# Differential attention with a mixture of experts: another memory layout for queries and keys

**Profiler page.** How to read it: one execution, slowest core, us unless ns; L and a number is a source line. 1 busy time by engine, 2 the same in 40 slices (tenths; PEclk the granted TensorE clock), 3 DMA queues, 4 the chain that set the end, 5 groups by cost and what they waited for, 6 DMA issues and landing times. The chain is left out here.

```text
span 5259.7 us, 117838 instructions
## 1 busy us (share of the span) xinstructions
PE 4960.7 (94%) x36176; PEld 3781.3 (72%) x36176; DVE 3657.9 (70%) x7302; ACT 3394.0 (65%) x4858; POOL 2756.0 (52%) x2779
## 2 busy tenths in 40 slices
PE   5877876999999999999999999999999999999998
PEld 4655654777777777777777777777776899998776
DVE  3322226999999999999999999999998422222115
ACT  2212215999999999999999999999998311111111
POOL 2121114778777877778777877787776000000110
PEclk8888887999999999999999999999999999998999
DMA  5433432211211211211211121121121201002977
GB/s 195 140 123 128 141 119 77 46 43 42 57 44 41 58 43 42 57 41 44 53 46 43 42 57 44 41 58 43 42 57 31 86 36 36 36 34 93 279 236 265
DMA packets 401199, 412.74 MB, mean 78 GB/s; under 512 B 105715, under 2 KB 313587, under 8 KB 395008
## 3 DMA queue, kind: packets, MB, share of 16 engines
q1 hardware_dynamic: 363776, 365.65, 24.3%
q0 software_dynamic: 16256, 21.30, 1.5%
q10 hardware_dynamic: 21120, 25.17, 1.4%
HBM read 281.50 MB, written 160.71 MB: 84 GB/s over the span
## 5 line engine op out<-in xcount | busy, mean ns | idle before, releaser
L720 ACT ACTIVATE attend_p<-attend_p,attend_nmax 128x2048 f32<-128x2048 f32 x1024 | 2057.3, 2009 | 199.8 <-DVE attend_p L754 199.8
L650 PE MATMUL attend_p_t<-attend_ident,attend_p 128*128 128x128 f32 x8192 | 1655.0, 279 | 9.1 <-ACT attend_aT L714 2.3
L628 PE MATMUL attend_p_s<-attend_k,attend_q 128*128 (+1 forms) x4096 | 1462.8, 438 | 35.8 <-DMA attend_q<-qd 33.6
L650 PEld LDWEIGHTS attend_p_t<-attend_ident,attend_p 128*128 128x128 f32 x8192 | 1061.1, 140 | 489.0 <-ACT attend_aT L714 238.2
L754 DVE TENSOR_SCALAR_CACHE_REDUCE attend_p<-attend_p_s,attend_low 128x1024 f32<-128x1024 f32 x1024 | 1303.9, 1273 | 60.8 <-PE attend_p_s L628 60.4
L754 DVE TENSOR_SCALAR_CACHE_REDUCE attend_p<-attend_p_s 128x1024 f32<-128x1024 f32 x1024 | 1243.7, 1215 | 61.0 <-PE attend_p_s L628 61.0
L653 PE MATMUL attend_p_t<-attend_ident,attend_p 128*128 128x128 f32 x4608 | 1068.5, 273 | 0.0
L714 ACT ACTIVATE attend_aT<-attend_p_t 128x512 f32<-128x512 f32 x1664 | 938.6, 589 | 68.1 <-PE attend_p_t L653 66.4
L830 POOL TENSOR_TENSOR attend_p<-attend_p,attend_coef 128x1024 f32<-128x1024 f32 x512 | 968.6, 1892 | 0.0
L829 POOL TENSOR_TENSOR attend_p<-attend_p 128x512 f32<-128x512 f32 x512 | 783.4, 1530 | 40.1
L628 PEld LDWEIGHTS attend_p_s<-attend_k,attend_q 128*128 128x128 f32 x4096 | 621.5, 192 | 95.0 <-DVE attend_p L754 58.4
(11 more groups left out here) (169 smaller groups left out, 6782.7 us busy)
## 6 DMA issues: line engine op xcount, KB each, us to landing
attend_k<-kd SPq DMA_DIRECT2D x128, 512.0 KB, 8.0
attend_q<-qd SPq DMA_DIRECT2D x1024, 64.0 KB, 2.3
experts_ewg<-in_wge SPq DMA_DIRECT2D x32, 704.0 KB, 6.1
experts_ewu<-in_wue SPq DMA_DIRECT2D x32, 704.0 KB, 7.4
qd<-project_hi SPq DMA_DIRECT2D x64, 256.0 KB
qd<-project_lo SPq DMA_DIRECT2D x64, 256.0 KB
kd<-project_hi SPq DMA_DIRECT2D x64, 256.0 KB
kd<-project_lo SPq DMA_DIRECT2D x64, 256.0 KB
```

Of the source, the lines that this page charges most:

```text
L628: last = pe.matmul(p_s[n % 2][:, c * 512:(c + 1) * 512], q[t][:, n // 2, :], k[:, bass.ds((i // BPB) % 2, 1), n // 2, at:at + 512].rearran ...
L650: last = pe.matmul(p_t[n % 2][:, c, :], p[t][0][:, at:at + P], ident[:, :], start=True, stop=added, is_transpose=True)
L720: act.activation(p[t][m][:, :], p[t][m][:, :], ACT.Exp, bias=nmax[:, t, m:m + 1], scale=-1.0, accum_out=sums[:, t, m:m + 1]).then_inc(expd, 1)
```

**Old kernel.**

| what | value |
|---|---|
| median of 3 runs | 5255.65 us |
| the profiled execution's own time | 5261.32 us |
| its span in the profile | 5259.7 us |
| mean granted TensorE clock over the span | 0.967 |
| TensorE matmul busy | 4960.7 us (94%) |
| VectorE / ScalarE / GpSimd busy | 3657.9 / 3394.0 / 2756.0 us |
| stores to `qd` and `kd` | 256, 256 KB each |
| loads of `q` | 1024, 64 KB each, median 2.3 us to landing |
| loads of `k` | 128, 512 KB each, median 8.0 us to landing |
| first load of `q` / last | 821.4 us / 4022.9 us |

**Reference program.**

```python
xn = _layernorm(x)
q1, k1, q2, k2, v = (heads(xn @ w.T) for w in (q1_w, k1_w, q2_w, k2_w, v_w))
attn1 = softmax(einsum('bhqd,bhkd->bhqk', q1, k1) / sqrt(32))
attn2 = softmax(einsum('bhqd,bhkd->bhqk', q2, k2) / sqrt(32))
attn = merge(einsum('bhqk,bhkd->bhqd', attn1 - lam * attn2, v)) @ o_w.T
out = x + attn + moe(xn)      # shared expert, and top 4 of 32 experts
```

**Patch.** Both DRAM tensors get the part (high or low) as outermost dimension, then one dimension of batch, head and feature, then the projection (1 or 2), then the token. A group's store goes to 128 equally spaced rows of 2 KB. A query tile's load, before one of 64 partitions (both parts), becomes two of 32 partitions, so there are four instead of two for a tile; the semaphore counts follow.

```diff
 # project, sync engine
-                            if m % 2 == 0:
-                                dst = qd[bass.ds(b, 1), 4 * ft:4 * ft + 4, bass.ds(c, 1), part * DH:(part + 1) * DH, m // 2, :]
-                                dst = dst.rearrange("b h c d t -> (b c h) d t")
-                            else:
-                                dst = kd[bass.ds(b, 1), 4 * ft:4 * ft + 4, part * DH:(part + 1) * DH, m // 2, bass.ds(c * BLK, BLK)]
-                                dst = dst.rearrange("b h d t -> (b h) d t")
+                            dst = (qd, kd)[m % 2][part, bass.ds(b * (H * DH) + ft * P, P), m // 2, bass.ds(c * BLK, BLK)]
                             sp.dma_start(dst, src).then_inc(out_slot[n % SLOTS], 16)
 # attend, sync engine
-                                             kd[bass.ds(new_head, 1), part * DH:(part + 1) * DH, :, :].rearrange("o p m t -> (o p) m t"))\
-                                  .then_inc(k_in, 16)
+                                             kd[part, bass.ds(new_head * DH, DH), :, :]).then_inc(k_in, 16)
                     for dup in range(2):
-                        sp.dma_start(q[t][dup * 64:dup * 64 + 64, :, :].bitcast(F32),
-                                     qd[bass.ds(i, 1), :, :, t * P:(t + 1) * P].rearrange("o p m t -> (o p) m t")).then_inc(q_in[t], 16)
+                        for part in range(2):
+                            r = dup * 64 + part * DH
+                            sp.dma_start(q[t][r:r + DH, :, :].bitcast(F32),
+                                         qd[part, bass.ds(g * DH, DH), :, bass.ds(c * BLK + t * P, P)]).then_inc(q_in[t], 16)
 # attend, tensor engine
-                    pe.wait_ge(q_in[t], i * 32 + 32)
+                    pe.wait_ge(q_in[t], i * 64 + 64)
 # build
-    qd = dram("qd", [B, H, BPB, 2 * DH, 2, BLK])
-    kd = dram("kd", [B, H, 2 * DH, 2, S])
+    qd = dram("qd", [2, B * H * DH, 2, S])
+    kd = dram("kd", [2, B * H * DH, 2, S])
```

More of the change, by code:

```diff
@@ L570, in _, with loads @@
         def _(sp):
-            def loads(i, new_head=None, v_head=None):
+            def loads(g, c, new_head=None, v_head=None):
+                i = g * BPB + c
                 for t in range(TPB):
@@ L602, in _ @@
             sp.dma_start(lamb[:, :], lam.broadcast_to([P, H])).then_inc(lam_in, 16)
-            loads(0, new_head=0, v_head=0)
-            for i in range(1, BPB):
-                loads(i)
+            loads(0, 0, new_head=0, v_head=0)
+            for c in range(1, BPB):
+                loads(0, c)
             with sp.Fori(1, HEADS) as g:
-                loads(g * BPB, new_head=g)
-                loads(g * BPB + 1, v_head=g)
+                loads(g, 0, new_head=g)
+                loads(g, 1, v_head=g)
                 with sp.Fori(2, BPB) as c:
-                    loads(g * BPB + c)
+                    loads(g, c)
             for n in range(PAIRS - 5, PAIRS):
@@ L1391, in build @@
     project(nc, x, (wq1, wk1, wq2, wk2, wv), wr, xe, xnt_d, qd, kd, vd, gate_d)
-    attend(nc, qd.rearrange("b h c p m t -> (b h c) p m t"), kd.rearrange("b h p m t -> (b h) p m t"),
-           vd.rearrange("b h p t d -> (b h) p t d"), lam, od.rearrange("(b c t p) (h d) -> b c t p h d", b=B, c=BPB, t=TPB, h=H))
+    attend(nc, qd, kd, vd.rearrange("b h p t d -> (b h) p t d"), lam, od.rearrange("(b c t p) (h d) -> b c t p h d", b=B, c=BPB, t=TPB, h=H))
     shared(nc, xnt_d, gate_d, wsg, wsu, wsd, acc)
```

**Forecast.** The prediction took the stores to bound the projection at 97 us a block; 64 us of work plus 5 us of gaps saves 28 us eight times, 224 us, less 10 us, about 214 us: 5042 us, range 4985 to 5120.

**After the run.** New time over old: 0.9469, so faster.

| | before | after |
|---|---|---|
| time, median of 4 runs | 5257.59 us | 4979.01 us |
| ratio, 95% interval | | 0.9469 (0.9451 to 0.9487) |
| span of the profiled execution | 5259.7 us | 4977.3 us |
| first load of `q` (end of projection) | 821.4 us | 539.0 us |
| last load of `q` minus first (attention) | 3201.5 us | 3204.0 us |

Of the 282.4 us between the two spans, 821.4 - 539.0 = 282.4 us lie ahead of the first query load. Attention is 2.5 us longer and all that follows 2.5 us shorter.

What follows compares the result with a forecast made beforehand.

Steps and rivals of the forecast that it cites:

- The stores bound the projection, because they used four of sixteen engines: Projection, eight blocks of 97 us: stores move 86 of 128 GB/s on about four engines; 128 rows should spread over all sixteen.
- A store's transfer, near 3 us, falls below 1.5 us: Projection stores: with one dimension of 128 rows over sixteen engines, a transfer falls from near 3 us to below 1.5 us.
- 64 us of TensorE work in a block, by a clock that rises: Projection block: TensorE work of 73 us at the granted clock, 59 us at full clock, taken as 64 us.
- 5 us of gaps left around the transposes: Projection block: 5 us of TensorE gaps remain around the transposes, added to 64 us of work for 69 us a block.
- 10 us taken off because the weights hold up the first block: First projection block: weights hold it up as before, so 10 us come off the 224 us saving, leaving about 214 us.
- Attention: 0 to +10 us for the doubled query loads: Attention: four query loads at 0.55 us need 2.2 us of the sync engine per 6.3 us row tile; 0 to +10 us.
- The rival: the 2 KB rows hold the stores and nothing is saved: Projection stores held by 2 KB rows, nothing saved; doubled query loads cost attention half a per cent: 5272 us; slower 0.03.

**Why the prediction was right in direction and short in size.**

**The cause of the gain is the number of DMA engines that carry a store of q or k.** The old destination had 4 heads as its outermost dimension and ran on four engines; one dimension of 128 rows runs on sixteen. With the new layout but one unused row after every 32, so that a store was 4 groups of 32 rows again (4 x 32), the kernel took 5257.84 us, the time of before; with one after every 64 (2 x 64) it took 5896.41 us, in a single run; with one after every 16 (8 x 16) its projection was 11 us longer than the changed kernel's. The median issue of the high parts' stores to `qd` was 4.79, 2.24, 0.98 and 0.34 us with 2 x 64, 4 x 32, 8 x 16 and the undivided 128 rows. The number of 2 KB packets in flight at once, counted from the recorded traces between 100 and 500 us, was most often 2, 4, 8 and 16 in the same order, and 4 in the kernel before. With the old layout and each store cut into four of 32 rows, the kernel took 5098.8 us, although it issues four times as many stores.

This is what the Trainium skill states in "DMA: Bandwidth & Descriptors", section "Why a DMA increments its semaphore by 16 and not by 1": the number of engines is the largest up to 16 that divides the slowest dimension, other than those of size 1, of both access patterns. By that rule the four shapes run on 2, 4, 8 and 16 engines, and the traces agree, in the packets in flight and in the rates of a full queue: 52 GB/s at 2 x 64, 102 GB/s at 4 heads of 32 rows, 193 GB/s at 8 x 16.

The prediction's steps, one by one:

- **The stores bound the projection, because they used four of sixteen engines.** Right. It was read from the stores' part of the DMA share, about a quarter (0.24), from ScalarE's 489 us of waiting for them, and from an issue of 2.24 us where the shortest took 0.54 us. In the changed kernel ScalarE did not wait for a store at all.
- **A store's transfer, near 3 us, falls below 1.5 us.** Right: in the full queue of the kernel before a store took 2.56 us, and in the changed kernel a store whose packets stand alone took 0.85 us from the first to the last. The 2.1 us from issue to landing are more than this transfer.
- **64 us of TensorE work in a block, by a clock that rises.** Nearly right: 62.3 us. Busy time times clock over 100 to 500 us of the kernel before, 305.70 of 400 us at 0.85, gives 63.5 us for its block of 97.8 us.
- **5 us of gaps left around the transposes.** This step failed: from 100 to 500 us none were left. In the kernel before, these were the waits of TensorE in that stretch (total us, times, longest us), the transposes being the first two, and the longest one of VectorE:

```profile
PE project_p_turn L246 <- ACT project_xnT L323: 29.8, 4, 8.0
PE project_p_turn L246 <- DVE project_xn L397: 13.5, 4, 4.1
PE project_p_proj L63 <- DVE project_lo L455: 51.5, 32, 5.2
DVE project_lo L455 <- ACT project_hi L342: 225.8, 54, 8.2
```

TensorE waited there for ScalarE and for VectorE, VectorE waited 225.8 us for ScalarE, and ScalarE was held by the stores. One cause stood behind both kinds of wait: the same two waits for the transposes measured 29.5 and 19.3 us in the kernel with stores of 4 x 32, and there were none in the kernels with 8 x 16 and with 128 rows. Gaps and work together were put at 69 us and measured 62.3 us, which over eight blocks is 54 us: 40 from the gaps, 14 from the work.

- **10 us taken off because the weights hold up the first block.** This failed too. The cast of the routing indices, which comes once a block, came first at 51.5 us before and at 52.7 us after, so what the weights hold up lies ahead of it, in both kernels alike. From the first to the second cast it took 109.0 us before (51.5 to 160.5 us) and 64.3 us after (52.7 to 117.0 us): there the change saved 44.7 us, more than the 34 us of each later block. From 50 to 100 us TensorE was busy 28.44 us before and all 50.00 us after. Why the first block saved more than the others stays open.
- **Attention: 0 to +10 us for the doubled query loads.** Right: 3201.5 us before, 3204.0 us after, and 3202.1 us with the old layout, stores cut into four and the old loads. Four loads took 2.64 us of the sync engine, not 2.2 us, which is still far below the 6.3 us of a tile. The attention half of the change neither gains nor costs anything that matters.
- **The rival: the 2 KB rows hold the stores and nothing is saved.** Refuted. The rows have 2 KB in every kernel here, at 2, 4, 8 and 16 engines, and doubling the loads cost 2.5 us and not half a per cent.

The gaps that were not left (40 us), the deduction for the first block (10 us) and the slightly high work (14 us) make 64 us, and the forecast of 5042 us lay 63 us above the 4979 us that were measured; runs of one kernel differ by more than the 1 us between the two. So the 282 us of the projection are the four engines' doing in two ways, with shares per block read from 100 to 500 us: 23.1 us of TensorE's idle time, and 12.4 us because its matmuls no longer ran partly at the lower clock.

**What to carry to other kernels.**

Look at the outermost dimension of every DMA (the runs here varied that of the destination): if it is small, lay the tensor out so that the rows of one transfer are equally spaced, or cut the transfer, as long as the queue that issues has time for it. The sign in a profile is an engine that waits for landings, with issue times far above their own minimum, while the mean DMA share looks low. How often the queue waits for its data is the weaker sign: at 13 of 256 stores in the kernel before, but at 66 in the kernel with 4 x 32 stores, which took the same time. And when a bound goes away, count the waits of other engines as its followers first: gaps that hang on a held engine go with it.

**What the runs showed of the hardware.**

- One DMA engine wrote 2 KB rows to DRAM at 26 GB/s with two or four at work on a store, and at 24 GB/s with eight; a 2 KB packet took a median 84 ns in all three cases. With the old layout and each store cut into four of 32 rows, up to 16 packets were in flight and one took a median 135 ns; why stays open. "DMA: Bandwidth & Descriptors" in the Trainium skill, section "Specifications", has about 27 GiB/s an engine, which is 29 GB/s; the rates with two and four engines come within some 10% of it.
- The issue of a query load cost nearly the same for 64, 32 or 16 rows: 0.552, 0.564 and 0.562 us median. Cutting a load in two nearly doubles the time of the queue that issues it. At 0.69 us from one to the next, eight loads a tile made attention 229 us longer.
- A store to 128 equally spaced rows was issued in 0.33 us, one to 4 x 32 rows (4 groups of 32, not equally spaced with each other) in 0.54 us at the least. The three-dimensional form does cost the sync engine time, about 0.2 us, but it did not bound anything.
- TensorE's granted clock went with how busy it was. Over 100 to 500 us it was 0.69 at 212 us of busy matmuls (one unused row after every 64), 0.85 at 306 us (before), 0.94 at 349 us (old layout, each store cut into four) and 0.99 at 400 us (after), as means over stretches at 1.2 and 2.4 GHz. "TensorE: Matmul & The Clock Gate" in the Trainium skill, section "Part 1: The HAM clock gate", puts it so that the throttled state is the default and activity releases it; the four stretches agree.
